# Four staged inputs, output buffers and bank pairs in turn in the table stages of a three-layer graph kernel

## The chip, the cores and the metric

The program runs on one core of a Trainium2 chip. The metric is device time in microseconds of one execution. Three runs of the kernel before gave 6329.19, 6332.61 and 6332.86 us, median 6332.61. One further execution was profiled: 6359.09 us, with a span of 6357.1 us from its first to its last instruction.

## The reference

The graph has 6250 nodes of 128 features and 100,000 edges (`src`, `dst`). The result is `x` plus two residual parts. The first is two GATv2 layers (3 heads of 128) with batch norms; the second is edge attention with 8 heads and a layer norm. Cut to the part that the change touches (`_gatv2`, called twice):

```python
def _gatv2(x, edge_index, Wl, bl, Wr, br, att, bias):
    xl = (x @ Wl + bl).reshape(n, h, d)        # gathered by src: the "gathered" table
    xr = (x @ Wr + br).reshape(n, h, d)        # used by dst:     the "local" table
    e = jax.nn.leaky_relu(xl[src] + xr[dst], NEG_SLOPE)
    score = jnp.einsum('ehd,hd->eh', e, att)
    ...                                        # softmax over the edges of a dst, weighted sum of xl[src]
    return out.reshape(n, h * d) + bias

h = jnp.maximum(_layernorm(x, axis=-1), 0.0)
x = x + _L0_gnn_ref(h, edge_index, ...)        # _gatv2, batch norm, relu, _gatv2, product, batch norm, relu
h = jnp.maximum(_layernorm(x, axis=-1), 0.0)
x = x + _L1_gnn_ref(h, edge_index, ...)        # edge attention
```

## The kernel before

The program is a row of blocks; in a block each engine runs its own list of instructions, and the next block begins when all of them have ended. In order: constants, the sort of the edges (counts by destination, slots, records), the tables that the edge loop reads (`slot_tables`), the edge loop of layer 1 (`gat_edges`), its node products (`node_layer`) and batch norm; then the tables of layer 2, its edge loop, node products and batch norm; then the tables and edges of the attention layer and the end (`finish`).

Nodes are worked in 49 blocks of 128 (`NB`; 6250 is padded to 6272). The features lie transposed in `k.hT`, 128 columns for a block. `table_parts` (L1101) makes both tables of a GATv2 layer: for each block a product with `Wl` (128 x 390 words: three heads of 128, and for each head two more columns that hold its dot product with `att` and its negative) and one with `Wr` of the same shape. The first goes to `xl_table` in HBM, from which the edge loop gathers rows; the second, with the biases added, stays in SBUF (`local`, in `node_area`).

The work of one block goes over four engines and SyncE's queue. ScalarE stages the block's features (`take`, L1157: a copy in layer 1, L1161; scale, shift and relu in layer 2, L1163), TensorE makes the two products into two PSUM banks (L1149 and L1150; each float32 product appears as two MATMUL instructions), ScalarE copies the first product to `out` (`copy`, L1165, instruction L1169), SyncE stores `out` to HBM (`store`, L1133, instruction L1135), and VectorE adds the biases to the second (`keep`, L1187, instruction L1191). `stage`, `out`, bank pairs and their semaphores are in two copies, `s` = 0 and 1, used in turn; `copy` of block t waits until the store of block t-2 has landed. `pipeline` (L94) writes the loop out: it unrolls two blocks in a turn, and `(1, take), (0, copy)` says that ScalarE stages block t+1 ahead of copying block t.

`table_parts` is used in two places. For layer 1 its parts stand at the end of the lists of the big sorting block (L452 to L613), behind the norm of the input. In the same block POOL scatters 800 columns of edge records to HBM (`Records.write`, L624, instruction L634), one indirect DMA of 125 records at a time; each reuses the semaphore of the one 16 before (`DEEP`) and waits for that one's landing. The block ends when POOL, SyncE (with all stores landed) and the others have ended; `slot_tables` follows, whose first instruction on VectorE is L917, and it reads the scattered records. After it the semaphores used so far are cleared on SyncE (`recycle`, L204) and `gat_edges` begins (its first instruction on VectorE is L1436). For layer 2 `node_tables` (L1200) is a block of its own, in which POOL has nothing to do; `gat_edges` follows and gathers from the table at once.

`residual_tables` (L1770) makes the tables of the attention layer in a like manner, with four staged inputs and four output buffers of 128 x 256 words (copy L1816, store L1794).

Of the kernel before, what the change touches and what calls it, by code (L numbers as in the profile page):

```python
# [9 lines left out]
ALU = mybir.AluOpType  # L10
# [3 lines left out]
ds = bass.ds  # L14

P = 128
# [6 lines left out]
NB = -(-N // P)  # L23
# [60 lines left out]
def reused(j):  # L84

    return later(j)


def snapped(eng, value):

    return value if isinstance(value, int) else eng.snap(value)


def pipeline(eng, groups, stages, unroll=2, number=False):  # L94

    ahead, behind = max(lead for lead, _ in stages), min(lead for lead, _ in stages)  # L100

    def at(turn, s):
        numbers = {}
        for lead, fn in stages:
            q = s + lead
            if isinstance(turn, int) and not 0 <= unroll * turn + q < groups:
                continue
            if not number:
                fn(turn + q // unroll, q % unroll)
                continue  # L110
            if q not in numbers:
                numbers[q] = snapped(eng, unroll * turn + q)
            fn(turn + q // unroll, q % unroll, numbers[q])

    first = -(-(unroll - behind) // unroll)
    last = (groups - ahead) // unroll
    for t in range(-ahead, unroll * first):
        at(t // unroll, t % unroll)
    with eng.Fori(first, last) as i:
        for s in range(unroll):  # L120
            at(i, s)
    for t in range(unroll * last, groups - behind):
        at(t // unroll, t % unroll)
# [134 lines left out]
def sort_by_dst(k, io, beside):  # L258
# [136 lines left out]
    with nc.Block() as block:  # L395
# [51 lines left out]
    norm_on_sync, norm_on_scalar, norm_on_tensor, norm_on_vector, wait_features = norm_parts(  # L447
        k, k.feat[:, -2 * COLS - 4 * P:-2 * COLS], k.y2, k.node[:, 0:NPAD], k.node[:, NPAD:2 * NPAD], io["x"], "0")
    table_on_sync, table_on_scalar, table_on_tensor, table_on_vector = table_parts(*layer_tables(k, io, 1))
    sorted_src = k.sem("r_sorted")  # L450
    R = CU
# [645 lines left out]
def by_head(v):  # L1097
    return v.rearrange("p (h w) -> p h w", h=H)


def table_parts(k, gathered_w, local_ws, gather_w, local_w, table, local, bias_rows, att, tag, relu=None):  # L1101

    nc = k.nc
    cut = Carver(k.work)
    w = cut(gather_w + local_w)
    bias = [cut(local_w) for _ in bias_rows]
    stage = [cut(P) for _ in range(2)]  # L1110
    out = [cut(gather_w) for _ in range(2)]
    att_bc = cut(HD) if att is not None else None
    loaded, order, weights_set = k.sem(f"w{tag}_loaded"), k.sem(f"w{tag}_order"), k.sem(f"w{tag}_weights")
    names = ("staged", "done", "copied", "kept", "stored")
    staged, done, copied, kept, stored = ([k.sem(f"w{tag}_{n}{s}") for s in range(2)] for n in names)
    table3 = table.rearrange("(b p) d -> b p d", p=P)
    n_loads = len(gathered_w) + len(local_ws) + len(bias_rows) + (att is not None)
    def on_sync(sp):
        for at, group in ((0, gathered_w), (gather_w, local_ws)):
            for v in group:  # L1120
                if att is None:
                    sp.dma_start(w[:, at:at + v.shape[1]], v).then_inc(loaded, 16)
                else:
                    sp.dma_start(by_head(w[:, at:at + HE])[:, :, 0:D], v.rearrange("p (h d) -> p h d", h=H)
                                 ).then_inc(loaded, 16)
                at += v.shape[1]
        for b, v in zip(bias, bias_rows):
            sp.dma_start(by_head(b)[:, :, 0:D], v.partition_broadcast(P).rearrange("p (h d) -> p h d", h=H)
                         ).then_inc(loaded, 16)
        if att is not None:  # L1130
            sp.dma_start(att_bc, att.rearrange("h d -> (h d)").partition_broadcast(P)).then_inc(loaded, 16)

        def store(j, s):  # L1133
            sp.wait_ge(copied[s], j + 1)
            sp.dma_start(table3[ds(2 * j + s, 1), :, :].rearrange("o p d -> (o p) d"), out[s]).then_inc(stored[s], 16)  # L1135

        pipeline(sp, NB, [(0, store)])
        for s in range(2):
            sp.wait_ge(stored[s], 16 * ((NB + 1 - s) // 2))

    def on_tensor(pe):
        pe.wait_ge(weights_set, 1)

        def products(j, s):
            pe.wait_ge(staged[s], j + 1)
            if reused(j):
                pe.wait_ge(copied[s], j)
                pe.wait_ge(kept[s], j)
            nc.tensor.matmul(k.bank[s][:, 0:gather_w], stage[s], w[:, 0:gather_w], start=True, stop=True)  # L1149
            nc.tensor.matmul(k.bank[2 + s][:, 0:local_w], stage[s], w[:, gather_w:gather_w + local_w],  # L1150
                             start=True, stop=True).then_inc(done[s], 1)

        pipeline(pe, NB, [(0, products)])

    def on_scalar(act):
        def take(j, s):
            if reused(j):  # L1157
                act.wait_ge(done[s], j)
            rows = k.hT[:, ds((2 * j + s) * P, P)]
            if relu is None:  # L1160
                nc.scalar.copy(stage[s], rows).then_inc(staged[s], 1)  # L1161
            else:
                nc.scalar.activation(stage[s], rows, ACT.Relu, bias=relu[1], scale=relu[0]).then_inc(staged[s], 1)  # L1163

        def copy(j, s):  # L1165
            act.wait_ge(done[s], j + 1)
            if reused(j):
                act.wait_ge(stored[s], 16 * j)
            nc.scalar.copy(out[s], k.bank[s][:, 0:gather_w]).then_inc(copied[s], 1)  # L1169

        pipeline(act, NB, [(1, take), (0, copy)])

    def on_vector(dve):
        do = Order(dve, order)
        dve.wait_ge(loaded, 16 * n_loads)
        if bias_rows:
            do(nc.vector.tensor_tensor(by_head(bias[0])[:, :, 0:D], by_head(bias[0])[:, :, 0:D],
                                       by_head(bias[1])[:, :, 0:D], ALU.add))
        if att is not None:
            by_att = out[0][:, 0:HD].rearrange("p (h d) -> p h d", h=H)  # L1180
            for v in (by_head(w[:, 0:HE]), by_head(w[:, HE:2 * HE]), by_head(bias[0])):
                do(nc.vector.tensor_tensor(by_att, v[:, :, 0:D], att_bc.rearrange("p (h d) -> p h d", h=H), ALU.mult))
                do(nc.vector.tensor_reduce(v[:, :, D], by_att, AX_X, ALU.add))
                do(nc.vector.tensor_scalar(v[:, :, D + 1], v[:, :, D], -1.0, None, ALU.mult))
        dve.sem_inc(weights_set, 1)

        def keep(j, s):  # L1187
            dve.wait_ge(done[s], j + 1)
            to = local[:, ds((2 * j + s) * local_w, local_w)]
            if bias_rows:  # L1190
                nc.vector.tensor_tensor(to, k.bank[2 + s][:, 0:local_w], bias[0], ALU.add).then_inc(kept[s], 1)  # L1191
            else:
                nc.vector.tensor_copy(to, k.bank[2 + s][:, 0:local_w]).then_inc(kept[s], 1)

        pipeline(dve, NB, [(0, keep)])

    return on_sync, on_scalar, on_tensor, on_vector


def node_tables(k, *parts):  # L1200

    on_sync, on_scalar, on_tensor, on_vector = table_parts(k, *parts)
    with k.nc.Block() as block:
        block.sync(on_sync)
        block.scalar(on_scalar)
        block.tensor(on_tensor)
        block.vector(on_vector)
# [963 lines left out]
```

## Time and profile before

| what | value |
|---|---|
| runs | 6329.19, 6332.61, 6332.86 us; median 6332.61 |
| profiled execution | 6359.09 us, of which the span is 6357.1 |
| mean granted clock of TensorE | 0.918 |
| busy: TensorE, VectorE, ScalarE, POOL | 78%, 85%, 71%, 62% of the span |
| tables of layer 1, first product to the next block's first VectorE instruction | 1405.8 to 1533.6 us |
| tables of layer 2, the same | 3361.4 to 3442.4 us |

The first page of a profile gives the span, busy time by engine, and the chain of work that ended last. The shares of busy time are means over stages that have different limits, so a stage is read by itself: the window view gives the busy time of each engine in a stretch, the view of waits says who waited for whom, and the timeline shows single instructions with the idle time ahead of them and what ended it. PE is TensorE's matrix product and PEld its weight load, DVE is VectorE, ACT ScalarE, SP SyncE. A name with a q (PEq, SPq) is an engine's queue, that is its waits, branches and DMA issues.

### The profile page before, as it was taken

How to read it: one execution, taken by the hardware profiler on the slowest of the kernel's cores; microseconds unless marked ns; L12 is line 12 of the kernel's file. 1: busy time of each engine (PE TensorE's matmuls, PEld its weight loads, DVE VectorE, ACT ScalarE, POOL GpSimd, SP SyncE). 2: the span in 40 equal slices, each digit the busy share in tenths (PEclk: the TensorE clock that was granted, in tenths of full speed). 3: DMA queues.
4: the chain of work that ended last, by engine and by line, in shares of the span. 5: the costliest groups of instructions: out<-in, count | busy, mean ns of one | idle time of the engine just before them, and what ended most of it. 6: DMA issues, size and time to landing. Idle time of an engine off the chain costs nothing. (4 is left out here: it accounts for less than half of the span.)

```text
span 6357.1 us, 128308 instructions
## 1 busy us (share of the span) xinstructions
PE 4955.3 (78%) x23046; PEld 2929.5 (46%) x23047; DVE 5389.1 (85%) x12788; ACT 4531.1 (71%) x20210; POOL 3927.1 (62%) x3546
## 2 busy tenths in 40 slices
PE   3787799934888888888886999999999765666663
PEld 2564355512444444444463444444444455555552
DVE  9989988843999999999974999999999866666666
ACT  5577799921899999999844999999999753333332
POOL 0587777783666666666602666666666217777773
PEclk9999999968999999999998999999999977777776
DMA  0373000023555555555613555555555434444444
GB/s 13 59 73 38 2 1 2 2 38 85 149 136 137 138 137 138 138 136 138 132 24 121 143 143 142 143 143 144 142 142 142 68 96 128 129 128 128 127 129 77
DMA packets 352738, 655.93 MB, mean 103 GB/s; under 512 B 110151, under 2 KB 201221, under 8 KB 352116
## 3 DMA queue, kind: packets, MB, share of 16 engines
q0 software_dynamic: 185888, 481.62, 31.1%
q1 hardware_dynamic: 166612, 172.14, 12.0%
q14 instruction: 211, 1.73, 0.1%
q8 instruction: 27, 0.44, 0.0%
HBM read 617.73 MB, written 33.88 MB: 103 GB/s over the span
## 5 line engine op out<-in xcount | busy, mean ns | idle before, releaser
L1269 POOL DMA_INDIRECT feat_area<-xl_table,feat_area x1856 | 2090.3, 1126 | 1411.8 <-PE bank L1343 606.4
L1330 PE MATMUL bank<-node_area,feat_area 128*128 x3712 | 1470.4, 519 | 304.9 <-issue 136.0
L1406 ACT ACTIVATE feat_area<-feat_area 128x128 f32<-128x128 f32 x5104 | 1605.5, 419 | 78.1 <-issue 78.1
L1422 ACT ACTIVATE feat_area<-feat_area 128x130 f32<-128x130 f32 x5568 | 1498.6, 332 | 199.2 <-DVE feat_area L1480 197.4
L1343 PE MATMUL bank<-feat_area 128*128 128x390 f32 x3712 | 1402.2, 500 | 72.1 <-ACT feat_area L1406 47.3
L634 POOL DMA_INDIRECT rec_by_dst<-feat_area,gather_col x800 | 972.4, 1215 | 243.7 <-issue 232.4
L1914 POOL DMA_INDIRECT feat_area<-kv_table,gather_src x832 | 811.0, 975 | 464.1 <-issue 252.5
L1330 PEld LDWEIGHTS bank<-node_area,feat_area 128*128 128x128 f32 x3712 | 642.6, 191 | 922.1 <-issue 665.0
L1422 ACT ACTIVATION_READ_ACCUMULATOR feat_area<-feat_area 128x1 f32 x5568 | 1055.5, 190 | 0.0
L1343 PEld LDWEIGHTS bank<-feat_area 128*128 128x128 f32 x3712 | 680.6, 191 | 623.0 <-issue 227.5
L1472 DVE TENSOR_TENSOR feat_area<-bank,feat_area 128x780 f32<-128x780 f32 x928 | 887.5, 956 | 31.9 <-DMA feat_area<-xl_table,feat_area 29.8
L1480 DVE SCALAR_TENSOR_TENSOR feat_area<-feat_area 128x780 f32<-128x780 f32 x928 | 887.3, 956 | 0.0
L1954 PE MATMUL bank<-feat_area 128*128 128x136 f32 x1664 | 347.4, 370 | 415.2 <-DVE feat_area L2025 415.2
L837 PE MATMUL bank<-feat_area 125*128 125x416 f16 x3200 | 571.9, 340 | 8.5 <-ACT feat_area L858 8.5
L1967 ACT ACTIVATE feat_area<-feat_area 128x32 f32<-128x32 f32 x208 | 47.7, 229 | 737.6 <-DVE feat_area L2014 737.6
L858 ACT ACTIVATE feat_area<-feat_area 125x128 f16<-125x128 f16 x1600 | 514.5, 391 | 70.2 <-DVE feat_area L795 50.3
L1519 DVE SCALAR_TENSOR_TENSOR node_area<-node_area,stays,bank 128x390 f32 x812 | 495.1, 610 | 15.6 <-PE bank L1343 15.3
L1954 PEld LDWEIGHTS bank<-feat_area 128*128 128x128 f32 x1664 | 291.2, 255 | 467.8 <-DVE node_area L2040 322.0
L837 PEld LDWEIGHTS bank<-feat_area 125*128 125x128 f16 x3200 | 312.6, 98 | 267.7 <-DVE feat_area L797 9.0
L797 DVE TENSOR_SCALAR feat_area<-feat_area 125x832 f16<-125x832 f16 x800 | 408.6, 511 | 0.0
L2001 DVE TENSOR_TENSOR feat_area<-feat_area,bank 128x512 f32<-128x512 f32 x208 | 142.9, 687 | 293.5 <-DMA feat_area<-kv_table,gather_src 293.4
L1003 DVE TENSOR_TENSOR feat_area<-iota_f,lo_col 128x256 f32<-128x256 f32 x928 | 381.2, 411 | 0.0
(337 smaller groups left out, 6927.1 us busy)
## 6 DMA issues: line engine op xcount, KB each, us to landing
feat_area<-lo_slot SPq DMA_DIRECT2D x464, 128.0 KB, 3.3
feat_area<-xl_table,feat_area POOLq DMA_INDIRECT x1856, 3.5
feat_area<-lo_slot_src SPq DMA_DIRECT2D x104, 256.0 KB, 3.6
node_area<-lo_edge SPq DMA_DIRECT2D x100, 256.0 KB
xl_table<-feat_area SPq DMA_DIRECT2D x98, 195.0 KB, 2.4
feat_area<-kv_table,gather_src POOLq DMA_INDIRECT x832, 2.8
rec_by_dst<-feat_area,gather_col POOLq DMA_INDIRECT x800
feat_area<-gates SPq DMA_DIRECT2D x348, 32.0 KB
```

The lines of the kernel that those rows point to most:

```text
L634: pool.indirect_dma_start(k.rec_d, bass.IndirectOffsetOnAxis(ap=self.pos[:, c:c + 1], axis=0), self.pay[:, c, :], None).then_inc(self.writ ...
L837: last = nc.tensor.matmul(out[n][m], self.to_lane[s][:, n * P:(n + 1) * P], self.to_tile[s][:, m * half:(m + 1) * half], start=False, stop ...
L858: last = nc.scalar.activation(self.to_lane[s][:, n * P:(n + 1) * P], self.at_lane[s], ACT.Copy, scale=self.piece[n][:, ds(c, 1)])
L1269: pool.indirect_dma_start(ring[:, at:at + HE], None, k.xl, bass.IndirectOffsetOnAxis(ap=index[s // CG][:, n:n + 1], axis=0)).then_inc(gath ...
L1330: last = nc.tensor.matmul(pair[s % 2][:, u, 0:HE], pick[s // 2 % 2][:, c:c + P], k.node[:, ds(columns[0], HE)], start=True, stop=True)
L1343: last = nc.tensor.matmul(sums_in[s % 2], place[s % 2][:, u * P:(u + 1) * P], ring[:, at:at + HE], start=u == 0, stop=u == GS - 1)
L1406: last = nc.scalar.activation(row[:, 0:D], row[:, 0:D], ACT.Copy, scale=row[:, D:D + 1])
L1422: last = nc.scalar.activation(at, at, ACT.Copy, accum_out=score_in[s // CG][:, to:to + 1])
L1472: nc.vector.tensor_tensor(z[s % V].rearrange("p (u e) -> p u e", u=GS), pair[s % 2][:, :, 0:HE], ring[:, s * W:(s + 1) * W].rearrange("p ( ...
L1480: nc.vector.scalar_tensor_tensor(out=zu, in0=zu, scalar=0.0, in1=att_w.unsqueeze(1).to_broadcast([P, GS, HE]), op0=ALU.max, op1=ALU.mult). ...
L1914: pool.indirect_dma_start(kv[s][:, u * KV:(u + 1) * KV], None, k.kv, bass.IndirectOffsetOnAxis(ap=rows, axis=0)).then_inc(gathered[s], 16)
L1954: last = nc.tensor.matmul(total[s % 2][u], place[s % 2][:, u * P:(u + 1) * P], wv[s % 2][:, u * VW:(u + 1) * VW], start=True, stop=True)
```

## The change

In `table_parts` the number of staged inputs, output buffers, bank pairs and semaphores of each kind goes from two to four (`R`). The products use banks 0 to 3 and 4 to 7 instead of 0, 1 and 2, 3. All five loops are unrolled by four blocks, ScalarE stages two blocks ahead instead of one, and at the end SyncE waits for four stores instead of two. The instructions for one block stay as they are.

```diff
--- before.py
+++ after.py
@@ -1107,12 +1107,13 @@
     cut = Carver(k.work)
     w = cut(gather_w + local_w)
     bias = [cut(local_w) for _ in bias_rows]
-    stage = [cut(P) for _ in range(2)]
-    out = [cut(gather_w) for _ in range(2)]
+    R = 4
+    stage = [cut(P) for _ in range(R)]
+    out = [cut(gather_w) for _ in range(R)]
     att_bc = cut(HD) if att is not None else None
     loaded, order, weights_set = k.sem(f"w{tag}_loaded"), k.sem(f"w{tag}_order"), k.sem(f"w{tag}_weights")
     names = ("staged", "done", "copied", "kept", "stored")
-    staged, done, copied, kept, stored = ([k.sem(f"w{tag}_{n}{s}") for s in range(2)] for n in names)
+    staged, done, copied, kept, stored = ([k.sem(f"w{tag}_{n}{s}") for s in range(R)] for n in names)
     table3 = table.rearrange("(b p) d -> b p d", p=P)
     n_loads = len(gathered_w) + len(local_ws) + len(bias_rows) + (att is not None)
     def on_sync(sp):
@@ -1132,11 +1133,11 @@
 
         def store(j, s):
             sp.wait_ge(copied[s], j + 1)
-            sp.dma_start(table3[ds(2 * j + s, 1), :, :].rearrange("o p d -> (o p) d"), out[s]).then_inc(stored[s], 16)
-
-        pipeline(sp, NB, [(0, store)])
-        for s in range(2):
-            sp.wait_ge(stored[s], 16 * ((NB + 1 - s) // 2))
+            sp.dma_start(table3[ds(R * j + s, 1), :, :].rearrange("o p d -> (o p) d"), out[s]).then_inc(stored[s], 16)
+
+        pipeline(sp, NB, [(0, store)], R)
+        for s in range(R):
+            sp.wait_ge(stored[s], 16 * ((NB + R - 1 - s) // R))
 
     def on_tensor(pe):
         pe.wait_ge(weights_set, 1)
@@ -1147,16 +1148,16 @@
                 pe.wait_ge(copied[s], j)
                 pe.wait_ge(kept[s], j)
             nc.tensor.matmul(k.bank[s][:, 0:gather_w], stage[s], w[:, 0:gather_w], start=True, stop=True)
-            nc.tensor.matmul(k.bank[2 + s][:, 0:local_w], stage[s], w[:, gather_w:gather_w + local_w],
+            nc.tensor.matmul(k.bank[R + s][:, 0:local_w], stage[s], w[:, gather_w:gather_w + local_w],
                              start=True, stop=True).then_inc(done[s], 1)
 
-        pipeline(pe, NB, [(0, products)])
+        pipeline(pe, NB, [(0, products)], R)
 
     def on_scalar(act):
         def take(j, s):
             if reused(j):
                 act.wait_ge(done[s], j)
-            rows = k.hT[:, ds((2 * j + s) * P, P)]
+            rows = k.hT[:, ds((R * j + s) * P, P)]
             if relu is None:
                 nc.scalar.copy(stage[s], rows).then_inc(staged[s], 1)
             else:
@@ -1168,7 +1169,7 @@
                 act.wait_ge(stored[s], 16 * j)
             nc.scalar.copy(out[s], k.bank[s][:, 0:gather_w]).then_inc(copied[s], 1)
 
-        pipeline(act, NB, [(1, take), (0, copy)])
+        pipeline(act, NB, [(2, take), (0, copy)], R)
 
     def on_vector(dve):
         do = Order(dve, order)
@@ -1186,13 +1187,13 @@
 
         def keep(j, s):
             dve.wait_ge(done[s], j + 1)
-            to = local[:, ds((2 * j + s) * local_w, local_w)]
+            to = local[:, ds((R * j + s) * local_w, local_w)]
             if bias_rows:
-                nc.vector.tensor_tensor(to, k.bank[2 + s][:, 0:local_w], bias[0], ALU.add).then_inc(kept[s], 1)
+                nc.vector.tensor_tensor(to, k.bank[R + s][:, 0:local_w], bias[0], ALU.add).then_inc(kept[s], 1)
             else:
-                nc.vector.tensor_copy(to, k.bank[2 + s][:, 0:local_w]).then_inc(kept[s], 1)
-
-        pipeline(dve, NB, [(0, keep)])
+                nc.vector.tensor_copy(to, k.bank[R + s][:, 0:local_w]).then_inc(kept[s], 1)
+
+        pipeline(dve, NB, [(0, keep)], R)
 
     return on_sync, on_scalar, on_tensor, on_vector
 
```

## Rows read from the trace of the kernel before

**Rows 1.** Head and chain on the profile's page.

```profile
span 6357.1 us, 128308 instructions
...
DVE 1%; ACT 0%; ACTq 0%; issue 0%
```

**Rows 2.** Window view, three stretches: busy us (instructions) by engine, clock, DMA share, GB/s.

```profile
core 0: us, PE busy (x) PEld busy (x) DVE busy (x) ACT busy (x) POOL busy (x), PEclk, DMA share, GB/s
1409.00:1499.00 90.00, 51.33 (x120) 22.61 (x118) 17.28 (x31) 20.15 (x59) 71.60 (x61) 0.94 0.34 66
1500.00:1531.00 31.00, 25.79 (x72) 12.49 (x70) 10.15 (x18) 12.74 (x36) 0.00 (x0) 1.00 0.34 121
3366.00:3438.00 72.00, 68.46 (x190) 32.77 (x188) 26.53 (x47) 42.66 (x93) 0.00 (x0) 1.00 0.35 130
```

**Rows 3.** Waits, 1400 to 1535: total us, times, longest.

```profile
ACT feat_area L1169 <- DMA xl_table<-feat_area: 86.8, 40, 5.5
```

**Rows 4.** Waits, 3350 to 3442.

```profile
ACT feat_area L1169 <- DMA xl_table<-feat_area: 28.4, 38, 1.6
```

**Rows 5.** Line L1135, issue to landing: 1408 to 1440, then 1500 to 1530.

```profile
DMA to landing us min/median/max: 4.9/5.5/6.1
...
DMA to landing us min/median/max: 2.2/2.3/2.9
```

**Rows 6.** Line L1169, 1500 to 1531: ns min/median/max, first and last start.

```profile
L1169 ACT COPY feat_area<-bank x19: 483/484/485, 1501.8 to 1530.2; 128x390 f32<-128x390 f32 x19
```

**Rows 7.** Line L1816 (last layer's copy): count, and its waits for the store.

```profile
L1816 ACT COPY feat_area<-bank x49: 372/372/373, 5158.9 to 5203.6; 128x256 f32<-128x256 f32 x49
...
  DMA kv_table<-feat_area: 0.2, 1
```

**Rows 8.** Timeline of PE, layer 2: start, us, instruction, merged count.

```profile
3366.20 0.82 PE L1149 MATMUL bank<-feat_area 128*128 128x390 f32 x2
...
3367.52 0.82 PE L1149 MATMUL bank<-feat_area 128*128 128x390 f32 x2
...
3368.83 0.82 PE L1149 MATMUL bank<-feat_area 128*128 128x390 f32 x2
...
3436.78 0.92 PE L1149 MATMUL bank<-feat_area 128*128 128x390 f32 x2 [0.25 <-ACT feat_area L1163]
```

**Rows 9.** Timeline of ACT, layer 2, one copy that waited and its successors.

```profile
3383.47 0.48 ACT L1169 COPY feat_area<-bank 128x390 f32<-128x390 f32 x1 [0.91 <-DMA xl_table<-feat_area]
3383.85 0.49 ACT L1163 ACTIVATE feat_area<-feat_area,bn_shift,bn_scale 128x128 f32 x1
3384.35 0.48 ACT L1169 COPY feat_area<-bank 128x390 f32<-128x390 f32 x1
```

**Rows 10.** Timeline of DVE around the ends of the blocks.

```profile
1529.84 0.56 DVE L1191 TENSOR_TENSOR node_area<-bank,feat_area 128x390 f32<-128x390 f32 x1 [0.63 <-PE bank L1150]
1533.56 0.06 DVE L917 MEMSET feat_area<- 128x4 int32 x1 [3.16 <-PEq L452]
...
1576.84 0.38 DVE L1436 MEMSET node_area<- 128x390 f32 x1 [7.53 <-PEq L206]
```

**Rows 11.** Line L634, 1409 to 1499 and 1200 to 1290; its last instruction.

```profile
L634 POOL DMA_INDIRECT rec_by_dst<-feat_area,gather_col x61: 1172/1177/1183, 1408.8 to 1497.7; - x61
...
L634 POOL DMA_INDIRECT rec_by_dst<-feat_area,gather_col x61: 1172/1181/1306, 1198.8 to 1288.8; - x61
...
1497.70 1.18 POOL L634 DMA_INDIRECT rec_by_dst<-feat_area,gather_col  x1 [0.30 <-issue]
```

**Rows 12.** Timeline of ACT, two copies close together and the next two.

```profile
1466.64 0.48 ACT L1169 COPY feat_area<-bank 128x390 f32<-128x390 f32 x1 [5.53 <-DMA xl_table<-feat_area]
...
1467.22 0.49 ACT L1169 COPY feat_area<-bank 128x390 f32<-128x390 f32 x1
...
1472.29 0.48 ACT L1169 COPY feat_area<-bank 128x390 f32<-128x390 f32 x1 [4.39 <-DMA xl_table<-feat_area]
...
1474.52 0.48 ACT L1169 COPY feat_area<-bank 128x390 f32<-128x390 f32 x1 [1.54 <-DMA xl_table<-feat_area]
```

## The prediction, made before the change was run

> **What bounds the kernel now.** I read the page's head and its chain first: the span is 6357.1 us, and the chain that ended last covers only its last per cent [rows 1], so it says nothing of the two places that the change touches. Each place has to be read as a stage of its own. `table_parts` runs twice: for layer 1 at the end of the sorting block, and for layer 2 as a block of its own. In both, a block of the program has to end before the next begins, so what ends the stage last sets the time.
>
> The stretches come next [rows 2]. In layer 1 there are two regimes. Until 1499 us GpSimd (POOL) is still scattering edge records (61 in the stretch), and the tables move at 66 GB/s; one store is 128 x 390 words, 199,680 bytes, so that is one block per 3.0 us. After it, 121 GB/s, 1.65 us per block. Layer 2 has no scatter: 130 GB/s, 1.54 us.
>
> Then the waits. ScalarE's copy of a product into `out` (L1169) waits for the store of two blocks before to land: 86.8 us in layer 1 [rows 3], 28.4 us in layer 2 [rows 4]. The copies are in order with the takes, so the late copy also delays the next staged input, and TensorE waits for that. Landing takes 5.5 us beside the scatter and 2.3 us without it [rows 5]. A copy takes 0.484 us [rows 6], so one turn of one buffer beside the scatter is 5.5 + 0.48 = 5.98 us; with two buffers that is 2.99 us per block, the pace that the 66 GB/s gave. The wait is the bound there, without remainder.
>
> **The change part by part.** *Four output buffers.* The same turns over four buffers allow a block per 5.98/4 = 1.50 us beside the scatter and (2.3 + 0.48)/4 = 0.70 us without. The kernel itself has a row for such a ring: the tables of the last layer (L1816) use four buffers, and their copy waits for a landing once, 0.2 us, in 49 blocks [rows 7]. So behind the store, what is late next?
>
> *Layer 2: TensorE is next.* At a granted clock of 1.00, the 2.4 GHz level [rows 2], blocks that follow without a gap start at 3366.20, 3367.52 and 3368.83 [rows 8]: 1.315 us per block. ScalarE needs 0.88 us for copy and take (3383.47 to 3384.35 [rows 9]), VectorE's keep is 0.56 us [rows 10]. So the stage becomes TensorE's: from block 2 (3366.20) to block 48 (3436.78) it took 70.6 us for 46 blocks; at 1.315 it takes 60.5. Gain 10.1 us. The start (weights and the first two blocks) and the tail (one copy, one landing) stay as they are. What the trace doesn't show is a TensorE loop turn with nothing else to wait for; the loop turns about half as often as before, so I bound this by 6 to 10.1 and take 10.1, since the clean rows follow each other without a gap.
>
> *Layer 1: POOL is next.* POOL's scatters are 1.18 us each at a gap of 0.30, the same beside the table stage as 200 us before it [rows 11]; so they are paced by POOL's own issue, and the last starts at 1497.70 and ends at 1498.88. The following block needs the scattered records and can't begin before. Today it begins (VectorE L917) at 1533.56, which is 2.9 us after the last copy's end (1530.2 + 0.48 [rows 6, 10]). How long after POOL's last issue it can begin has no row: nothing for the landing gives 1499.2, the store's landing of 5.5 gives 1504.9; I take the same 2.9 us as after a copy, so 1502. Gain 31.5 us, between 28.7 and 34.4, if the tables are done by then. They are if a block takes at most (1499 - 1409)/48 = 1.9 us beside the scatter; the sum above says 1.50, TensorE's own pace 1.31.
>
> That the landing stays at 5.5 us with four stores in flight is the weakest step, and the rows bear on it once. Two copies ended only 0.58 us apart (1466.64 and 1467.22, plus 0.48 each); the copies that waited for their stores came at 1472.29 and 1474.52 [rows 12], 5.2 and 6.8 us after. So the first of the pair took its usual time and the second 1.6 us more: landing is part delay, which more buffers hide, and part queue, which they don't. If all of it were delay, a block takes 1.50 us; if stores in a bunch land as far apart as these, 2.2 us; if nothing helps, the 3.0 of now. I take the first, up to the 1.9 us at which the tables still end with the scatter, as it comes from 30 copies and not from one pair; 2.2 is the middle case below and 3.0 the other end.
>
> The Trainium skill ("DMA: Bandwidth & Descriptors", section "Queues, rings and completion order") says that a transfer's count on the semaphore lands only after every earlier write of that DMA engine, across its queues. The trace agrees that stores land later beside the scatter, 5.5 against 2.3 us. By this rule alone a store would also wait for the three stores ahead of it, which is the first rival.
>
> *Small parts.* Five semaphores for each of two more buffers, in two tables: 20 more to clear between blocks. The clearing after the first sort lies in a gap of 7.53 us [rows 10] in which some 95 semaphores are cleared (counted in the code), with the barriers: at most 0.08 us each, so 0 to 1.6 us in all; I take 1. Inputs two blocks ahead instead of one: `take` now waits for the product four blocks before, which is done before the copy queued behind it on ScalarE could run; nothing. SyncE issues as many stores as before, each behind the wait for its copy; nothing. Products alternate over eight banks; reuse waits on a block four earlier, nothing.
>
> Sum: 31.5 + 10.1 - 1 = 40.6 us. Against the profiled execution, 6357.1 + 2.0 around it = 6359.1, that is 6318.5. The runs shown have their median at 6332.61, 26.5 us below the profiled one; the stage times are microseconds of stalls and I carry them over unscaled: 6332.6 - 40.6 = 6292.0.
>
> **The rivals.** (1) *Beside the scatter the write path, not the buffer count, sets 3.0 us per store*: more stores in flight only land later. For it: the DMA engines are busy a third of the stretch in either regime [rows 2], and stores land late all the same beside the scatter; and the pair. Against: the second of the pair came 2.2, not 3.0, after the first. Then as now some 19 copies are left at 1500 (x19 from 1501.8 to 1530.2, 1.58 apart [rows 6]); at 1.31 they take 18 x 0.27 = 4.9 us less, some 2 more from the blocks already standing in banks. Gain 7 + 10 - 1 = 16: 6316.6. This is also the case in which the change does in layer 1 not what it says. (2) *The middle, 2.2 us per store*: 42 blocks are out when the scatter ends, 7 remain, 9.2 us, last copy at about 1508: gain 22 + 10 - 1 = 31: 6301.6. (3) *POOL becomes slower.* Each scatter reuses a semaphore of 16 scatters before, 16 x 1.48 = 23.7 us. Today no scatter waits more than the usual 0.30 gap. If stores in a bunch hold the scatters' landing past 23.7 us, POOL stalls and its end, the new bound, moves out. If a group of one store per 3.0 us let only one scatter through instead of two, 49 scatters would take 147 us and the last 12 another 18: 1409 + 165 = 1574, 40 us later than the block begins now, so +40 - 10 + 1: 6364. It decides from a mean of 2.1 us per scatter (end at 1534). Against it: 1.18 us without any spread through all 61. (4) *Neither gain arrives* since the next blocks start on something else: 6330. Against it: VectorE's first instruction after layer 1's stage was released by the block's end (PEq L452 [rows 10]).
>
> **How the numbers follow.** Forecast (6287 to 6297) 0.49; middle (to 6310) 0.22; write path (6310 to 6322) 0.19; nothing 0.06; slower 0.04. A measurement of this kernel tells about 0.2% (12.7 us) from no change: faster is below 6319.9. Two thirds of the write-path case lie below it: 0.49 + 0.22 + 0.13 = 0.84 faster; 0.06 + 0.06 = 0.12 same; 0.04 slower. The range runs from 6287 (POOL's landing free, no clearing cost: 34.4 + 10.1 = 44.5, rounded out) to 6318, the write-path case with a landing's spread.
>
> **What would show it.** In layer 2, L1169's wait for the store near 0 and products of L1149 starting 1.31 us apart at clock 1.00, the stage 10 us shorter. In layer 1, L1169 waits less than 30 us, the tables' last copy before POOL's last scatter, L634 still at 1.18 us and the next block about 1502. It is wrong if landings beside the scatter grow to 8 us or more (rivals 1 and 2: the last copy after 1500), or if L634's gaps grow (rival 3).

## The result and the profile after

The changed kernel takes 6386.5 us (median of six runs, 6377.0 to 6391.2) where the kernel before takes 6332.6 (six runs): a ratio of 1.0086, interval 1.0076 to 1.0096. It is slower by 54 us; the prediction had it 40.6 us faster. The profiled execution after has a span of 6375.2 us, 18.1 above that of before. It is the lowest of its six runs while the one of before lies 26.5 us above its median, so the profiles show places and sizes of single waits, and the medians the totals.

From the page of after: the span, the DMA queue that fetches instructions, and ScalarE's line of the edge loops (5104 of one shape; busy, mean ns, idle time just ahead and what ended it). The queue's figures are packets, MB and share of the DMA engines' time.

```profile
span 6375.2 us, 127978 instructions
...
q14 instruction: 212, 1.74, 0.1%
...
L1407 ACT ACTIVATE feat_area<-feat_area 128x128 f32<-128x128 f32 x5104 | 1609.5, 420 | 122.1 <-issue 122.1
```

Now the rows that answer to those of before. From `stage` on, lines in `table_parts` and behind it are one higher. Windows of the two stages (compare [rows 2]):

```profile
core 0: us, PE busy (x) PEld busy (x) DVE busy (x) ACT busy (x) POOL busy (x), PEclk, DMA share, GB/s
1387.00:1500.00 113.00, 73.05 (x192) 34.40 (x190) 27.58 (x49) 32.88 (x95) 87.04 (x74) 0.91 0.69 88
...
3393.00:3463.00 70.00, 66.24 (x195) 38.10 (x196) 30.30 (x57) 41.61 (x94) 0.00 (x0) 0.94 0.36 133
```

ScalarE's waits (total us, times, longest) for a store and for a product, in layer 1 and then in layer 2 ([rows 3, 4]):

```profile
ACT feat_area L1170 <- DMA xl_table<-feat_area: 59.7, 42, 2.9
ACT feat_area L1170 <- PE bank L1151: 10.3, 5, 7.1
...
ACT feat_area L1170 <- PE bank L1151: 35.4, 49, 13.0
```

The line of the store, L1136, in layer 1 and in layer 2 ([rows 5]):

```profile
DMA to landing us min/median/max: 5.6/7.2/8.8
...
DMA to landing us min/median/max: 2.0/2.1/2.5
```

GpSimd's scatter beside the stage ([rows 11]), with the first and last start:

```profile
L634 POOL DMA_INDIRECT rec_by_dst<-feat_area,gather_col x74: 1172/1177/1185, 1386.8 to 1495.1; - x74
```

The timeline: the next block's first VectorE instruction, and TensorE in layer 2 ([rows 8, 10]):

```profile
1502.07 0.06 DVE L917 MEMSET feat_area<- 128x4 int32 x1 [23.16 <-PEq L452]
...
3401.96 0.82 PE L1150 MATMUL bank<-feat_area 128*128 128x390 f32 x2
...
3403.28 0.82 PE L1150 MATMUL bank<-feat_area 128*128 128x390 f32 x2
...
3404.59 0.82 PE L1150 MATMUL bank<-feat_area 128*128 128x390 f32 x2
```

In layer 2 the waits for a store are gone (28.4 us before) and TensorE's blocks start 1.31 us apart, as forecast. In layer 1 they are smaller, 59.7 instead of 86.8, and the next block begins at 1502.07, the forecast to a tenth, though half by luck (below). So both table stages got shorter. The loss is elsewhere. Cut at the first copy of each stage, at the next block (L917) and at the set-up of each edge loop (L1436 before, L1437 after), the two profiles read:

| stretch | before | after | difference |
|---|---|---|---|
| start to layer 1's first copy (unchanged code) | 1408.8 | 1386.9 | -21.9 |
| first copy to the next block (layer 1's tables) | 124.8 | 115.2 | -9.6 |
| next block to the edge loop's set-up | 43.3 | 43.6 | +0.3 |
| **set-up to layer 2's first copy: edge loop 1, products, norm (unchanged code)** | 1787.6 | 1854.1 | **+66.5** |
| layer 2's first copy to its edge loop's set-up | 78.0 | 67.2 | -10.8 |
| the rest | 2914.7 | 2908.2 | -6.5 |

The ends of that stretch in the timelines: layer 2's first copy before, then the set-up (before: 1576.84 [rows 10]) and layer 2's first copy after.

```profile
3364.43 0.48 ACT L1169 COPY feat_area<-bank 128x390 f32<-128x390 f32 x1 [13.41 <-PE bank L1150]
```

```profile
1545.70 0.38 DVE L1437 MEMSET node_area<- 128x390 f32 x1 [8.19 <-PEq L206]
...
3399.77 0.48 ACT L1170 COPY feat_area<-bank 128x390 f32<-128x390 f32 x1 [12.98 <-PE bank L1151]
```

The 66.5 us are lost in layer 1's edge loop, none of whose lines the change touches. ScalarE's waits in that loop, before (with those in layer 2's loop below) and then after:

```profile
ACT feat_area L1406 <- issue: 72.2, 26, 4.6
...
ACT feat_area L1406 <- issue: 5.9, 26, 0.2
```

```profile
ACT feat_area L1407 <- issue: 116.1, 52, 4.6
```

"issue" is time in which the engine waited for nothing that the profile shows. It came 26 times before and 52 times after. One turn of the loop (16 groups of edges) shows where: ScalarE's timeline at the turn's end, before and then after.

```profile
2085.28 0.20 ACT L1428 COPY feat_area<-bank 128x51 f32<-128x51 f32 x1
2088.10 1.86 ACT L1406 ACTIVATE feat_area<-feat_area 128x128 f32<-128x128 f32 x6 [2.62 <-issue]
```

```profile
2067.01 0.20 ACT L1429 COPY feat_area<-bank 128x51 f32<-128x51 f32 x1
2069.61 1.57 ACT L1407 ACTIVATE feat_area<-feat_area 128x128 f32<-128x128 f32 x5 [2.40 <-issue]
2072.91 0.40 ACT L1407 ACTIVATE feat_area<-feat_area 128x128 f32<-128x128 f32 x1 [1.73 <-issue]
```

Before, ScalarE stalls once per turn, at the branch back. After, it stalls there and again six instructions later. Meanwhile the instruction queue is at work: from 1640 to 3200 us in the trace of before (layer 1's edge loop) it moved 140 packets, from 3560 to 5000 (layer 2's loop, the same code a second time, with 5.9 us of such idle time in all) only 5:

```profile
q14 instruction: 140, 1.15, 0.3%
...
q14 instruction: 5, 0.04, 0.0%
```

The packets are of 8192 bytes, 128 instructions of 64 bytes, and the loop on ScalarE is 313 instructions long. So layer 1's loop is fetched anew each turn (about five packets) and layer 2's is not. The change adds 24 instructions to ScalarE's list ahead of layer 1's loop (its table loop is unrolled by four), which moves the loop's first instruction from number 1058 to 1082 of the compiled list (counted from 0, labels left out).

The Trainium skill ("Runtime: NRT & Kernel Launch", section "Instruction fetch mechanics") describes this cost: instructions are held in a small buffer that is filled in order, and a taken branch to a place no longer held waits for a fetch. It gives pieces of 16 KiB, 256 instructions, two of them held for most engines. The packets of 8 KiB here speak for half that piece, so the period was put to a test.

### The profile page after: what moved, and what is told of

The parts are those of the page before. It is cut to its first block and busy times, and to the rows that moved or that the text cites. A ratio compares the mean times of both kernels' runs of the same rounds, so it can differ in the third digit from the quotient of the medians.

```text
span 6375.2 us, 127978 instructions
## 1 busy us (share of the span) xinstructions
PE 4942.4 (78%) x23046; PEld 2924.5 (46%) x23047; DVE 5385.9 (84%) x12788; ACT 4535.2 (71%) x20210; POOL 3922.7 (62%) x3546
## 5 line engine op out<-in xcount | busy, mean ns | idle before, releaser
L1344 PE MATMUL bank<-feat_area 128*128 128x390 f32 x3712 | 1425.3, 507 | 118.4 <-ACT feat_area L1407 64.1
L634 POOL DMA_INDIRECT rec_by_dst<-feat_area,gather_col x800 | 969.4, 1212 | 243.7 <-issue 234.0
```

Source lines behind the costliest of these rows:

```text
L634: pool.indirect_dma_start(k.rec_d, bass.IndirectOffsetOnAxis(ap=self.pos[:, c:c + 1], axis=0), self.pay[:, c, :], None).then_inc(self.writ ...
L1344: last = nc.tensor.matmul(sums_in[s % 2], place[s % 2][:, u * P:(u + 1) * P], ring[:, at:at + HE], start=u == 0, stop=u == GS - 1)
```

## The experiments

Theory A was that the position of ScalarE's loop in its instruction list makes the loss; theory B that the four buffers do, through what they leave behind for the edge loop. The tool is a row of waits on a semaphore that was reached long before, put where ScalarE is idle; they change nothing but the position of what follows (two waits are packed into one instruction). Ahead of layer 1's loop they stand behind the tables' part on ScalarE, ahead of layer 2's in the batch norm of layer 1. The numbers of waits differ from run to run:

```diff
             table_on_scalar(act)
+            for _ in range(46):
+                act.wait_ge(looked, 1)
...
+            for _ in range(120 if tag == "1" else 0):
+                act.wait_ge(k.seen, 1)
```

The kernel before was run again beside each group of runs, as its time differs from chip to chip (6332.6 to 6354.4 us). Source lines that a run adds move the line numbers of what follows.

**The position alone, without the change** (46 waits, none in the batch norm).

> The kernel before, with its two staged inputs, and 24 more instructions on ScalarE, early on, where it waits for GpSimd anyway: they are waits on semaphores that are long reached, and they move layer 1's edge loop by as much in ScalarE's instruction stream (its first instruction from number 1058 to 1082) as the change does, and touch nothing of the tables. Theory A (the position of ScalarE's loop): layer 1's edge loop gets the second stall per turn that the changed kernel shows, ScalarE's idle time without a cause in it goes from 72 to about 116 us, and the time is 6332.6 plus the 66 us that the loop lost in the two profiles, up to 95 us by the timed runs (54 lost and 41.6 won): 6395 to 6430 us. Theory B (what the four buffers leave behind for the edge loop: the tables' stores, their times, the buffers' places): no change, 6333 within 5 us.

6428.1 us beside 6353.1 of the kernel before on the same chip: ratio 1.0115 (1.0098 to 1.0132), 75 us lost with the tables untouched. The stretch from set-up to layer 2's first copy is 1860.9 us (1854.1 with the change). Its ScalarE line and instruction queue:

```profile
q14 instruction: 212, 1.73, 0.1%
...
L1408 ACT ACTIVATE feat_area<-feat_area 128x128 f32<-128x128 f32 x5104 | 1609.7, 421 | 126.3 <-issue 126.3
```

Theory B is out: the loss comes without the change.

**The change with its loops moved on** (78 and 120 waits; then 206, none in the batch norm), **and the kernel before with its loops moved on** (126 and 200).

> The changed kernel with 40 more such waits on ScalarE ahead of layer 1's edge loop (first instruction 1122 instead of 1082) and 60 more ahead of layer 2's (2147 instead of 2047, so 99 past a multiple of 128 and of 256). By the two profiles, a loop that starts here is not stalled whether the stream is fetched by 128 or by 256 instructions. Theory A: layer 1's edge loop runs as layer 2's does, with some 6 us of idle time without a cause instead of 116, and 6386.5 less 110 to 165 us, some 6220 to 6275 us. Theory B: 6386 within 6 us.

> The changed kernel with 104 more such waits on ScalarE ahead of layer 1's edge loop: its first instruction is number 1186, which is 34 past a multiple of 128 as in the kernel before, but 162 past a multiple of 256 (34 before). Theory A in its form with 128 instructions to a fetched piece: the loop has one stall per turn as in the kernel before, and the time is 6332.6 less the 41.6 us of the tables, 6291 us, which was the prediction. Theory A with 256 to a piece: no stall, 6220 to 6275 us as in the run with 40. Theory B: 6386 within 6 us.

> The kernel before with 64 more such waits on ScalarE ahead of layer 1's edge loop (1122, as in the changed kernel with 40) and 100 more ahead of layer 2's (2163). Theory A: no stall in either loop, 6332.6 less some 66 to 72 us, 6260 us or below by up to 35; and the difference to the changed kernel with 40 is the change's own worth, 41.6 us by the prediction. Theory B: 6333 within 5 us.

Beside the same 6353.1 us: 6270.2 (ratio 0.9870, 0.9853 to 0.9886), 6331.2 (0.9961, 0.9947 to 0.9975) and 6293.9 (0.9902, 0.9885 to 0.9918). The first is the fastest of the four and its loop is without stalls:

```profile
q14 instruction: 84, 0.68, 0.1%
...
L1409 ACT ACTIVATE feat_area<-feat_area 128x128 f32<-128x128 f32 x5104 | 1605.8, 419 | 11.0 <-issue 11.0
```

The second, 128 instructions beyond the kernel before, has the edge loop of the kernel before to the microsecond (1788.4 against 1787.6 us); with pieces of 256 it would have been stall-free (with two of them held, a loop of 313 reaches into a third from 56 of 256 starting places, which can't be true of two places 128 apart). The period is 128, not the Trainium skill's 256. But its gain over the kernel before is 21.9 us, not 41.6, and the two stall-free kernels differ by 23.7: the tables themselves are worth about half of the sum.

**Where the edge is** (148 and 60 waits; 164 and 48). The second stall of the changed kernel comes six instructions into a loop that starts at 1082, so a piece should begin at 1088, and pieces at 64 past each multiple of 128.

> The changed kernel with 75 more of the waits on ScalarE: layer 1's edge loop starts at its instruction 1157, 5 past a multiple of 128 (layer 2's at 2152). The second stall of the changed kernel comes six instructions into a loop that starts at 1082, so the pieces of 128 would begin at 64, 192, ... 1088; the 313 instructions of the loop then lie in three pieces if it starts 0 to 71 into one, and in four otherwise; in three they stay, in four they are fetched anew each turn. This loop starts 69 into a piece: no stall, layer 1's edge loop as with 40 waits (1727.5 us from the start of the loop's set-up to the tables of layer 2), 6270 us if the chip is the one of the earlier runs, 1.3% below the kernel before. Rival (the stall grows and falls smoothly with the distance from some position, without an edge between this run and the next): this run and the next within 15 us of each other.

> The same with eight instructions more ahead of the loop: it starts at 1165, 77 into a piece, and reaches into a fourth one by its last six instructions. By the pieces it is fetched anew each turn, with one stall at the turn's branch, as in the kernel before: 1788 us from the set-up to layer 2's tables, 6331 us, 0.3 to 0.4% below the kernel before and 60 us above the run that starts eight instructions earlier. Rival: as that run, 6270 us, or within 15 us of it.

6272.9 us (0.9866, 0.9850 to 0.9883) and 6338.2 us (0.9972, 0.9962 to 0.9983) beside 6354.4: eight instructions, 65 us. ScalarE's line of the first, then of the second:

```profile
L1409 ACT ACTIVATE feat_area<-feat_area 128x128 f32<-128x128 f32 x5104 | 1605.7, 419 | 10.6 <-issue 10.6
```

```profile
L1409 ACT ACTIVATE feat_area<-feat_area 128x128 f32<-128x128 f32 x5104 | 1605.5, 419 | 81.5 <-issue 81.5
```

All positions together; "into a piece" counts from 64 past a multiple of 128, and packets are those of q14 in the whole run:

| kernel | tables | first instruction | into a piece | pieces touched | stalls a turn | packets | set-up to layer 2's first copy |
|---|---|---|---|---|---|---|---|
| before | two | 1058 | 98 | 4 | 1 | 211 | 1787.6 |
| a_shift104 | four | 1186 | 98 | 4 | 1 | 213 | 1788.4 |
| a_start1165 | four | 1165 | 77 | 4 | 1 | 213 | 1792.7 |
| after | four | 1082 | 122 | 4 | 2 | 212 | 1854.1 |
| b_shift24 | two | 1082 | 122 | 4 | 2 | 212 | 1860.9 |
| b_shift64_100 | two | 1122 | 34 | 3 | 0 | 83 | 1726.9 |
| a_shift40_100 | four | 1122 | 34 | 3 | 0 | 84 | 1727.6 |
| a_start1157 | four | 1157 | 69 | 3 | 0 | 83 | 1726.9 |

The last column follows the position and takes no notice of the tables.

**What the tables are worth, layer by layer** (78 and 180 waits; 126 and 120). The other kernel has the two tags the other way round.

```diff
-    R = 4
+    R = 4 if str(tag) == "1" else 2
...
-        pipeline(act, NB, [(2, take), (0, copy)], R)
+        pipeline(act, NB, [(R // 2, take), (0, copy)], R)
```

> Four in turn in the tables of layer 1 alone (two in layer 2), both edge loops placed without stalls (1122 and 2153). To be compared by its ratio to the kernel before with the two runs of that kind (0.9902 with two in turn in both, 0.9870 with four in both). By the prediction's sum layer 1 is worth 31.5 us: a ratio of 0.9852. By the pace of the stores seen in the runs so far (2.0 to 2.1 us for a block beside GpSimd's scatter, where the sum had the scatter as the bound) it is worth 12 to 20 us: 0.987 to 0.988.

> Four in turn in the tables of layer 2 alone (two in layer 1), both edge loops placed without stalls (1122 and 2147). The prediction has layer 2's part at 10.1 us, and the stage took 63.9 to 64.5 us in the runs with four and 73.6 to 75.0 us with two: a ratio of 0.9886 beside 0.9902, and 1.31 us from one block to the next.

Ratios 0.9880 (0.9864 to 0.9897) and 0.9895 (0.9878 to 0.9911) beside 0.9902 with two in both: layer 1 is worth some 14 us, layer 2 some 4, each, as a difference of two ratios, with an interval of about 15 either way. The timed runs alone settle neither layer; the stages do: in layer 1 first copy to the next block 108.3 us with four there and 130.7 with two, in layer 2 first copy to last copy's end 63.9 us with four and 72.7 with two.

**Which of the three things counts.** The tables' code with depths of their own: `O` output buffers, `D_` staged inputs and bank pairs, waits counted back by that many blocks (here 4 and 2, with one block staged ahead; then 2 and 4, with two staged ahead; 102 and 96 waits, then 74 and 68).

```diff
-    R = 4
-    stage = [cut(P) for _ in range(R)]
-    out = [cut(gather_w) for _ in range(R)]
+    R, O, D_ = 4, 4, 2
+    stage = [cut(P) for _ in range(D_)]
+    out = [cut(gather_w) for _ in range(O)]
```

> One of the three parts of the change alone: four output buffers, two staged inputs and two bank pairs, edge loops placed without stalls (1122 and 2123). If layer 1's pace is set by how many stores are under way, the time from the first copy of layer 1's tables to the first instruction of the next block is that of four in turn (107 to 117 us in the six profiles with four, 125 to 133 in the four with two), and layer 2's stage stays at 73 to 75 us, since there the bank pairs are waited for. If the banks and the staged inputs are what counts in layer 1, it stays at 125 to 133 us.

> The other two parts alone: four staged inputs and four bank pairs, two output buffers, edge loops placed without stalls (1122 and 2123). If the stores under way set layer 1's pace: 125 to 133 us there, as with two of all. In layer 2, where the prediction has TensorE as the bound with four, two output buffers suffice if a store lands in the 2.2 us of the kernel before: 64 us, and if not 73 us.

With four output buffers alone: ratio 0.9878 (0.9858 to 0.9898), layer 1's first copy to the next block 119.9 us, layer 2's stage 65.0. With two: 0.9913 (0.9893 to 0.9933), 131.7 and 70.3. By these two profiles the output buffers make the gain, in layer 1 all of it and in layer 2 most (with two of all, layer 2's stage averages 73.8). For layer 2 the expectation missed: four output buffers suffice without more banks, and two still wait there although a store lands in 2.1 us and four banks stand ready,

```profile
ACT feat_area L1176 <- DMA xl_table<-feat_area: 25.3, 40, 1.4
```

and the 119.9 lie above the 107 to 117 expected, in an execution whose tables began early (1386.8) and in which the scatter was the bound.

**Eight output buffers** (loops at 1120 and 2123 without any added wait; bank pairs and staged inputs stay at four).

```diff
-    R = 4
-    stage = [cut(P) for _ in range(R)]
+    R, S = 8, 4
+    stage = [cut(P) for _ in range(S)]
```

> The changed kernel with eight output buffers instead of four (staged inputs and bank pairs stay at four), ScalarE's edge loops at 1120 and 2123 without added waits. Theory A (the stores beside GpSimd's scatter are at what the write path takes, some 2.2 to 2.4 us for a block of 195 KB): layer 1's pace does not change, each store only lands later, 7 to 9 us becoming 13 to 18, and the time from the first copy to the next block is 107 to 117 us; 6270 us, a ratio of 0.987. Theory B (each store merely takes long, and more of them under way give more): the tables end with the scatter, some 95 us to the next block, as the prediction had it, 15 us less than with four: a ratio of 0.9845.

6256.1 us beside 6333.2, ratio 0.9878 (0.9862 to 0.9895): no better than four. Its waits for stores in layer 1:

```profile
ACT feat_area L1179 <- DMA xl_table<-feat_area: 37.5, 29, 2.4
```

The lines of the store and of the copy there:

```profile
DMA to landing us min/median/max: 4.2/12.8/16.1
...
L1179 ACT COPY feat_area<-bank x49: 484/485/488, 1393.1 to 1473.3; 128x390 f32<-128x390 f32 x49
```

And the next block on VectorE's timeline:

```profile
1508.25 0.06 DVE L917 MEMSET feat_area<- 128x4 int32 x1 [36.73 <-PEq L452]
```

Neither theory as stated: the copies go faster (80.8 us for the stage instead of 96 to 111), so the write path is not full at four; but landing grows with the depth. The last copy now ends 27.5 us ahead of the start of GpSimd's last scatter (1501.3), and the next block comes 7.0 us after that all the same. Counted from the 1560-byte packets of the stores between 1412 and 1470 us, a block of tables takes 2.97 to 3.06 us with two output buffers (five profiles), 2.04 to 2.32 with four (seven), 1.77 with eight.

## Why the prediction was wrong

**The step that failed: "Small parts".** It went through the change's semaphores, staging, stores and banks, and costed them at 1 us. ScalarE's instruction list grew by 24 as well, and the sum has no term for that, nor any rival. Measured, it is 75 us (b_shift24), almost twice all the rest. No row that I had shown pointed to it, but the page of before did: its line for L1406 has 78.1 us of idle time by "issue", and the view of waits puts 72.2 of them into layer 1's loop and 5.9 into the same code in layer 2.

```profile
L1406 ACT ACTIVATE feat_area<-feat_area 128x128 f32<-128x128 f32 x5104 | 1605.5, 419 | 78.1 <-issue 78.1
```

That asks why one copy of a loop stalls and another doesn't; the answer, position, makes any change of code length ahead of it a change of the time. The stalls alone explain 44 of the 66.5 us of the profiles (116.1 less 72.2). Beside the stall-free loop (1726.9 us, 5.5 of them idle by "issue"), one stall a turn costs 61 us for 67 us of stalls, and two cost 127 for 111: the second costs more than its own length, and why no run shows. What the step did count, the clearing of 20 more semaphores, was small as it said: next block to set-up grew by 0.3 us.

**Layer 2: right** in size and as a stage of TensorE: 9.6 us (four profiles with two in turn average 73.8 us from first copy to last copy's end, six with four 64.2), forecast 10.1, at the forecast 1.31 us a block.

**Layer 1: the bound was named rightly, its next value wrongly.** The store's landing held the stage, and more output buffers alone free it (out4_rest2, out2_rest4). But the 1.50 us per block took landing to stay at 5.5 us, the step called the weakest; it rose to 7.2 in after and to as much as 8.6 in the other runs with four, past the 8 us named as a sign of being wrong, and a block took 2.04 to 2.32 us. That is the middle rival's 2.2. The first rival, 3.0 us as before, did not come. The Trainium skill ("DMA: Bandwidth & Descriptors", "Queues, rings and completion order") says that a transfer's count lands only after every earlier write of its DMA engine; the traces agree in that stores land later the more of them are under way (5.5, 7.2 and 12.8 us with two, four and eight), but not in proportion, and so more buffers did gain. From the first copy to the next block the five profiles with two output buffers average 130.4 us (124.8 to 132.8), the seven with four 112.8 (107.2 to 119.9): 17.6 us, not 31.5.

**"Next block about 1502" was met by luck.** The tables of that execution began 21.9 us earlier than in before, because the unchanged sort ahead of them ended earlier; over all thirteen profiles the first copy lies between 1386.8 and 1414.3, with no order by kernel. So the tables were done by 1482.8 and the scatter became the bound as forecast. In a_shift104, where they began at 1404.9, they ended at 1507.6, after the scatter, and the next block came at 1515.7. The wait for the stores, which I wanted below 30 us, told it: 59.7. A time on the clock was a poor test; the length of the stage would have been a good one.

**POOL is not slowed** (rival 3): a scatter takes 1172 to 1185 ns with four. Where it is the bound (after, out4_rest2, out8_rest4) the next block begins 7.0 to 7.1 us after the start of its last scatter, not 4.3.

**The sum that would have held**: 17.6 + 9.6 gives 27; two pairs of runs that share the placement of layer 1's loop differ by 21.9 (a_shift104 and before) and 23.7 us (a_shift40_100 and b_shift64_100). With the loop's place of before, the change is faster by 0.4%, and the forecast of "faster" would have stood with half its size; with its loop stall-free it is 1.3% faster than the kernel before, of which the placement alone gives 1.0% (b_shift64_100).

## What to carry to other kernels

When a change alters how many instructions stand ahead of a long loop on an engine, look whether that loop, or another copy of it, idles with no releaser just behind its branch and whether instruction fetches run beside it; if so, the position of the loop is a term of the sum, and a row of dead instructions ahead of it can be worth more than the change (here 59 us for 64 of them, b_shift64_100, against 22 to 24). To judge a change, compare it at the same position of the loop. More buffers shorten a wait for a landing only by the part of the landing that doesn't grow with the depth, and only to the next bound; write the test for it as a stage's length, not as a time of day.

## What the runs showed of the hardware

- A loop of 313 instructions on ScalarE that branches back 26 times: no stall where it began 32, 34 and 69 instructions into a piece of 128; one stall of 2.4 to 3.3 us a turn (4.6 to 5.9 at the last) at 77 and 98; a second of 1.3 to 2.4 us (more at the last) at 122. This fits a buffer in which a loop that lies in three pieces stays (a start at 0 to 71, since 3 x 128 - 313 = 71), while one that touches a fourth is fetched anew each turn: 211 to 213 packets in the whole run instead of 83 or 84, about five more for each of 26 turns. Four pieces make 512 instructions, the size that the Trainium skill ("Runtime: NRT & Kernel Launch", "Instruction fetch mechanics") gives for most engines; that the loop needs one piece less than this because a further one is fetched ahead is only argued. Why pieces begin at 64 past a multiple of 128 in this numbering no run shows, nor that it would hold in another program.
- Packets of instructions differ in size by queue: q14's are of 8192 bytes, those of the other instruction queue, q8, of 16384 (27 before and 28 after on the pages). Which engine q8 serves no run shows.
- Stores beside the scatter of small records land later the more of them are under way: medians between 1410 and 1495 us are 5.3 to 5.4 us with two, 7.2 to 8.6 with four, 13.5 with eight (12.8 over all 49), while the time per block falls from 3.0 to 2.2 to 1.8 us. Without the scatter a store lands in 2.1 to 2.3 us with four as with two.
